# Float32 projections in four tile positions of 64 by 64, with transposes in two halves of 64 rows and a third buffer

### What does this kernel compute?

```python
x = x + window_mixing(group_norm(x))          # 4 x 4 windows through a 16 x 16 linear map
z1 = group_norm(x)                            # [b, 64 channels, 256, 256]
a, b_, c = ln1(z1), ln2(z2), ln3(z3)          # layer norms over the 64 channels
z12 = (a @ l1_w + l1_b) * sigmoid(a @ g1_w + g1_b)
z13 = (a @ l2_w + l2_b) * sigmoid(a @ g2_w + g2_b)
p2 = (b_ @ l3_w + l3_b) * sigmoid(b_ @ g3_w + g3_b)
p3 = (c @ l4_w + l4_b) * sigmoid(c @ g4_w + g4_b)
z = einsum('bikc,bkjc->bijc', p2, z12) + einsum('bikc,bjkc->bjic', p3, z13)
z = sigmoid(a @ g5_w + g5_b) * (ln5(z) @ l5_w + l5_b)
out = x + elu(z)                              # all in float32
```

### Which lines change?

The projections write 64 output partitions each instead of 128, so that a pair takes four products (row half and pixel half) where it took two. From unit 16 of p2 on, in z13 and in p3, a transpose is done as two of 64 rows by 128 columns, pixel half 0 into bank 0 and pixel half 1 into bank 1, so that each unit uses both banks and its transposes wait for the copy of the unit just before. ScalarE copies both banks in one instruction. Those units take three turned buffers in rotation instead of two. In these two loops ScalarE copies unit u + 2 ahead of the sigmoid of unit u. The first half of p2 and the transposes of z12 stay as they were.

```diff
@@ -350,6 +350,16 @@
             kt, i = unit // (UNITS_SET // 2), unit % (UNITS_SET // 2) * 2 * UNIT
             return view(A, kt * C * HALF + i, [[UNIT, 2], [HALF, C], [1, UNIT]])
 
+        def by_halves(unit):
+
+            return unit >= UNITS_SET // 2 and set_of(unit) != Z12
+
+        def turned_ap(unit):
+
+            if unit < UNITS_SET // 2:
+                return aT[unit % 2]
+            return (*aT, Z[:, 3 * NPX:3 * NPX + UNIT * TILE] if set_of(unit) == P2 else g5_out[2])[unit % 3]
+
         def unit_ap(unit, dims):
             return view(S[slot_of[chunk_of(unit)]], unit % CHUNK_UNITS * UNIT * TILE, dims)
 
@@ -534,10 +544,21 @@
                 def turn(unit):
 
                     scaled(pe, unit)
-                    wait(pe, evac, unit - 1)
                     x = unit_ap(unit, [[1, UNIT * TILE]])
+                    if not by_halves(unit):
+                        wait(pe, evac, unit if unit == UNITS_SET else unit - 1)
+                        for t in range(UNIT):
+                            ins = pe.transpose(bank[unit % 2][:, t * P:(t + 1) * P], x[:, t * TILE:(t + 1) * TILE], ident)
+                        ins.then_inc(turned, 1)
+                        return
+                    wait(pe, evac, unit)
                     for t in range(UNIT):
-                        ins = pe.transpose(bank[unit % 2][:, t * P:(t + 1) * P], x[:, t * TILE:(t + 1) * TILE], ident)
+                        for px in range(2):
+                            half_px = slice(px * C, (px + 1) * C)
+                            o = bank[px][:, t * C:(t + 1) * C]
+                            if set_of(unit) == Z13:
+                                o = view(bank[px], t * COLS, [[P, 2], [1, COLS]])
+                            ins = pe.transpose(o, x[half_px, t * TILE:(t + 1) * TILE], ident[half_px, half_px])
                     ins.then_inc(turned, 1)
 
                 def project(unit):
@@ -548,11 +569,11 @@
 
                     wait(pe, lin_r if unit < UNITS_SET // 2 else gated, free)
                     for t in range(UNIT):
-                        for h in range(2):
-                            half_rows = slice(h * C, (h + 1) * C)
-                            x = aT[unit % 2][half_rows, t * P:(t + 1) * P]
+                        for h, px in ((0, 0), (1, 1), (0, 1), (1, 0)):
+                            half_rows, half_px = slice(h * C, (h + 1) * C), slice(px * C, (px + 1) * C)
+                            x = turned_ap(unit)[half_rows, t * P + px * C:t * P + (px + 1) * C]
                             w = view(W_OF[s][half_rows, :], h * C, [[TILE, 2], [1, C]])
-                            o = ps[:, at + h * BANK + t * P:at + h * BANK + (t + 1) * P]
+                            o = ps[half_px, at + h * BANK + t * P:at + h * BANK + (t + 1) * P]
                             ins = pe.matmul(o, x, w, start=True, stop=True)
                     ins.then_inc(proj, 1)
 
@@ -563,11 +584,11 @@
                     pe.wait_ge(evac, UNITS_SET + 8 * (wb + 1))
                     pe.wait_ge(gated, free)
                     for t in range(2):
-                        for h in range(2):
-                            half_rows, parts = slice(h * C, (h + 1) * C), 3 - h
-                            x = zT[wb % 2][half_rows, (m + t) * P:(m + t + 1) * P]
+                        for h, px in ((0, 0), (1, 1), (0, 1), (1, 0)):
+                            half_rows, half_px, parts = slice(h * C, (h + 1) * C), slice(px * C, (px + 1) * C), 3 - h
+                            x = zT[wb % 2][half_rows, (m + t) * P + px * C:(m + t) * P + (px + 1) * C]
                             w = view(W_OF[Z12][half_rows, :], h * C, [[TILE, parts], [1, C]])
-                            o = ps[:, at + h * BANK + t * Z12_TILE:][:, 0:parts * C]
+                            o = ps[half_px, at + h * BANK + t * Z12_TILE:][:, 0:parts * C]
                             ins = pe.matmul(o, x, w, start=True, stop=True)
                     ins.then_inc(proj, 1)
 
@@ -698,16 +719,22 @@
 
                         dst = view(zT[wb % 2], e * UNIT * M, [[P, COLS], [M, UNIT], [1, M]])
                         src = view(bank[unit % 2], 0, [[1, COLS], [P, UNIT], [COLS, M]])
+                    elif not by_halves(unit):
+                        dst, src = turned_ap(unit), bank[unit % 2]
+                        if unit >= 2:
+                            act.wait_ge(proj, unit - 1)
                     else:
-                        dst, src = aT[unit % 2], bank[unit % 2]
+                        dst = view(turned_ap(unit), 0, [[P, UNIT], [C, 2], [1, C]])
+                        src = view(ps, 0, [[C, UNIT], [BANK, 2], [1, C]])
                         if s == Z13:
 
-                            dst = view(dst, 0, [[COLS, UNIT], [P, M], [1, COLS]])
-                            src = view(src, 0, [[P, UNIT], [COLS, M], [1, COLS]])
-                        if unit % UNITS_SET >= 2 or s == P3:
-                            act.wait_ge(proj, slots_of(unit - 2) + 1)
-                        elif s == Z13:
-                            act.wait_ge(g5_st[unit % 2], 16 * g5_stores(unit % 2))
+                            dst, src = turned_ap(unit), view(ps, 0, [[BANK, 2], [1, 2 * P]])
+                        if s == Z13 and unit % UNITS_SET < 3:
+                            act.wait_ge(g5_st[unit % 3], 16 * g5_stores(unit % 3))
+                        else:
+                            act.wait_ge(proj, max(slots_of(unit - 3) + 1, UNITS_SET // 2))
+                        if unit == UNITS_SET // 2:
+                            act.wait_ge(st_Z, 32 * len(X_Z))
                     act.activation(dst, src, ACT.Copy).then_inc(evac, 1)
 
                 def sigmoid(g):
@@ -797,13 +824,13 @@
                         copy_turned(half + m - MIXSLOTS + 2)
 
                 for u in range(half, UNITS_SET):
+                    if u + 2 < UNITS_SET:
+                        copy_turned(u + 2)
                     sigmoid(u)
                     if u == half + 3:
                         root(last_p2)
                         act.wait_ge(gn_var, 2)
                         act.activation(t_a, t_b, ACT.Sqrt).then_inc(gn_root, 1)
-                    if u + 2 < UNITS_SET:
-                        copy_turned(u + 2)
                 for e in range(8):
                     copy_turned(UNITS_SET + e)
                 for wb in range(WB // 2):
@@ -822,9 +849,9 @@
                     act.wait_ge(tri, g + 1)
                     act.activation(group_ap(g), group_sums(g), ACT.Copy).then_inc(z_1, 1)
                 for u in range(Z13 * UNITS_SET, 4 * UNITS_SET):
-                    sigmoid(slots_of(u))
                     if u + 2 < 4 * UNITS_SET:
                         copy_turned(u + 2)
+                    sigmoid(slots_of(u))
 
                 for g in range(NTRI):
                     act.wait_ge(*((z_less, g + 1) if g < LATE_GROUPS else (z_2, g + 1)))
```

### Where does the old version spend its time?

The page is one execution under the profiler, slowest core; times in us unless marked ns, Lnnn a source line. Parts: engine busy times, 40 slices in busy tenths (PEclk is TensorE's granted clock), DMA queues, the critical chain, the costliest instruction groups (busy, mean ns, idle before and its releaser), DMA issues.

```text
span 498.7 us, 9695 instructions; the slowest of 8 cores (484.8 to 498.7 us)
## 1 busy us (share of the span) xinstructions
PE 413.3 (83%) x3472; PEld 323.1 (65%) x3472; DVE 374.1 (75%) x981; ACT 276.1 (55%) x574; POOL 265.3 (53%) x238
## 2 busy tenths in 40 slices
PE   0786564998987878699889899999999998991993
PEld 0365454433333767587667899788888887991892
DVE  2987885788999878388777540489988984799595
ACT  1056462374766475477667633666666664234594
POOL 0699492000633338978988000376878740850397
PEclk9999786798999799799989899999999998997797
DMA  8969993199997444269995100344454405506935
GB/s 225 332 222 286 340 336 129 44 258 354 296 322 247 165 168 171 85 213 305 328 334 193 64 1 1 123 142 162 171 170 170 155 17 114 143 2 163 257 131 207
DMA packets 48599, 94.13 MB, mean 189 GB/s; under 512 B 18724, under 2 KB 35494, under 8 KB 40872
## 3 DMA queue, kind: packets, MB, share of 16 engines
q1 hardware_dynamic: 27304, 72.54, 44.6%
q10 hardware_dynamic: 21248, 20.97, 13.4%
HBM read 68.34 MB, written 25.17 MB: 187 GB/s over the span
## 4 chain that ended last, share of the span: by engine, by line
PE 47%; DVE 14%; POOL 13%; DMA 12%; ACT 7%; issue 4%; ACTq 1%; SPq 1%; POOLq 0%; DVEq 0%
PE ps L556 14%; PE ps L540 10%; PE ps L581 7%; DMA arena<-x 7%; PE ps L571 6%; DVE arena L874 6%; PE ps L626 5%; DMA arena<-z 4%; POOL arena L470 4%; POOL arena L467 4%; POOL arena L491 3%; POOL arena L519 2%; ACT arena L782 2%; DMA arena<-matrices 2%; ACT arena L779 2%
## 5 line engine op out<-in xcount | busy, mean ns | idle before, releaser
L467 POOL TENSOR_TENSOR arena<-arena 128x512 f32<-128x512 f32 x126 | 146.2, 1177 | 177.5 <-DVE arena L892 100.1
L556 PE MATMUL ps<-arena 64*128 64x128 f32 x1536 | 116.4, 294 | 1.7 <-ACT arena L711 1.1
L540 PE MATMUL ps<-arena 128*128 128x128 f32 x512 | 88.6, 301 | 26.2 <-ACT arena L711 15.7
L556 PEld LDWEIGHTS ps<-arena 64*128 64x128 f32 x1536 | 98.2, 196 | 18.7 <-issue 16.2
L719 ACT ACTIVATE arena<-ps 128x512 f32<-128x512 f32 x96 | 57.4, 598 | 70.2 <-PE ps L556 55.2
L937 DVE TENSOR_TENSOR arena<-ps,arena 128x512 f32<-128x512 f32 x80 | 55.0, 688 | 46.8 <-ACT arena L719 45.8
L540 PEld LDWEIGHTS ps<-arena 128*128 128x128 f32 x512 | 58.5, 149 | 47.3 <-issue 25.8
L711 ACT ACTIVATE arena<-ps 128x512 f32<-128x512 f32 x128 | 75.8, 595 | 9.2 <-PE ps L540 9.0
L626 PE MATMUL ps<-arena 128*128 128x512 f32 x128 | 62.8, 636 | 5.5 <-ACT arena L782 5.5
L922 DVE TENSOR_TENSOR arena<-arena 128x512 f32<-128x512 f32 x74 | 65.2, 891 | 0.1
L874 DVE BATCH_NORM_STATS2 arena<-arena 128x6 f32<-128x128 f32 x256 | 54.0, 280 | 11.9 <-DMA arena<-z 11.9
(11 more groups left out here) (113 smaller groups left out, 398.6 us busy)
## 6 DMA issues: line engine op xcount, KB each, us to landing
arena<-z SPq DMA_DIRECT2D x24, 1024.0 KB, 6.9
arena<-x SPq DMA_DIRECT2D x16, 1024.0 KB, 20.7
x_cols<-arena ACTq DMA_DIRECT2D x16, 512.0 KB, 4.6
x_rows<-arena ACTq DMA_DIRECT2D x16, 512.0 KB, 6.4
arena<-x_cols SPq DMA_DIRECT2D x8, 1024.0 KB, 7.6
arena<-x_rows SPq DMA_DIRECT2D x8, 1024.0 KB, 5.2
sg_d<-arena ACTq DMA_DIRECT2D x16, 256.0 KB, 7.3
arena<-x_cols SPq DMA_DIRECT2D x16, 256.0 KB, 6.3
```

What stands on the lines that cost most here:

```text
L467: pool.tensor_tensor(x, x, factor_ap(unit, shift_p, shift_3, shift_x), ALU.add).then_inc(shifted, 1)
L540: ins = pe.transpose(bank[unit % 2][:, t * P:(t + 1) * P], x[:, t * TILE:(t + 1) * TILE], ident)
L556: ins = pe.matmul(o, x, w, start=True, stop=True)
```

### What were the times without the change?

| what | value |
| --- | --- |
| time, median of 3 runs | 501.46 us (500.09 to 501.79) |
| profiled execution: its own time, and its span | 500.51 us, 498.7 us |
| spans of the 8 cores | 484.8 to 498.7 us, clock 0.921 to 0.953 |
| TensorE matmuls, weight loads | 413.3 us busy (83%), 323.1 us (65%) |
| VectorE | 374.1 us (75%) |
| ScalarE | 276.1 us (55%) |
| GpSimd | 265.3 us (53%) |
| projections of p2, z13, p3 (L556) | 1536 records, 116.4 us busy, mean 294 ns |
| projections of z12 (L571) | 512 records, 52.4 us busy, mean 329 ns |
| transposes (L540) | 512 records, 88.6 us busy, mean 301 ns |
| chain that ended last | PE 47%, DVE 14%, POOL 13%, DMA 12%, ACT 7% |

### Did it help?

The edit saved 0.61% of the run time.

The changed kernel takes 497.9 us (median of 20 runs, 494.89 to 502.47); the kernel before took 501.38 us (20 runs) on the same chips. The ratio is 0.9939 with a 95% interval of 0.9911 to 0.9967, so it is faster by 0.6%: 3.1 us by the ratio and 3.5 us between the medians, where 6.5 were predicted. Runs in which one half of the chip's cores was slowed are left out of the ratio, but not of the medians.

The account below looks back on a forecast made before the run. The prediction took TensorE to set the pace in z13 and p3, with VectorE right behind capping the gain; 64 units give 6 to 10 us, so 501.5 minus about 6.5 gives 495.0 us, range 485.0 to 515.0.

Parts of the forecast that it names:

- TensorE's projections set the pace in z13 and p3: In the 64 units of z13 and p3 between 312 and 420 us, TensorE's projections follow one another 1.68 us apart.
- the streaming of the projections would stay the same: Projections: 32 records over four positions instead of sixteen over two row halves, same moving columns, staying near 1.0 to 1.1 us.
- transposes and turns would save 0.15 to 0.25 us per unit: In z13 and p3, transposes streaming 64 columns and no turn from 128 rows to 64 save 0.15 to 0.25 us per unit.
- VectorE would let only 0.14 us per unit through: VectorE, busy 41.28 of 45.00 us or 1.54 us per unit, lets at most 0.14 us per unit through, slightly more in p3.
- 64 units give 6 to 10 us: Total gain over the units of z13 and p3; about 6.5 us after some is lost to waits on loads.
- milder rival: A fixed cost per record gives 505 to 515 us; no chance of its own, slower by over 0.3% had 0.37.
- z12 and p2's second half would give nothing: No gain counted in z12, where GpSimd is busy 48.27 of 55 us beside TensorE's 49.51, nor in p2's second half.

### Why the direction was right and the size was not

The main cause of the measured outcome: transposes in halves, with the smaller turn between forms, and a quicker start of the projections took 0.25 us off each of the 64 units of z13 and p3 (1.68 to 1.43 us), about 16 us. Most of it was given back, because the projections in four positions doubled TensorE's instructions, and TensorE repeatedly stood still until the next packet of them had been loaded. The changed kernel kept 3.5 us (501.38 to 497.9). With the projections back in two positions (64 rows by 128 columns, as before the change) and all else as changed, it took 488.67 us, 2.7% under the kernel before.

- **That TensorE's projections set the pace in z13 and p3** was right: one projection followed the other every 1.68 us, and shortening the unit shortened the stage (105.6 to 101.5 us).
- **That the streaming of the projections would stay the same** was right. The four positions run side by side: four records start together every 0.109 us, where pairs started every 0.112 us, eight times per unit in both. Each position still sees eight records of 128 columns.
- **That transposes and turns would save 0.15 to 0.25 us per unit** was right. From the first transpose to the first projection record it was 0.58 us and became 0.39 us, 0.19 us less. Whole transposes started 0.11 us apart, four per unit; those in halves start in pairs 0.06 us apart once under way, four pairs, and their records take 0.46 us instead of 0.66. The other 0.06 us of the 0.25 us are the projection's, most of it at its start: the second group follows the first after 0.160 instead of 0.213 us. Four positions alone on the kernel before gave the same 0.06 us of a unit, and that kernel took 498.6 us (ratio 0.9947). Whole transposes and two positions, with only the third buffer and ScalarE's order of the change, left the unit at 1.68 us and the kernel at 501.14 us (ratio 0.9967). Weight loads take 0.133 us instead of 0.188; that this is the reason is likely, but not shown. The Trainium skill, "TensorEngine Tiling (Array Packing)", Tiling Modes, states that changing the tiling mode, and not just the tile, drains the array; the traces agree: with transposes and projections both of 64 by 128 the projection starts 0.29 us after the first transpose, and with projections of 64 by 64 0.39 us after it, for the same 0.46 us of transposes. So beside transposes in halves the four positions lose more on the turn than they gain at the start: in the kernel that used both kinds in turn, a unit took 1.36 us with two positions and 1.43 us with four.
- **That VectorE would let only 0.14 us per unit through** was wrong. The prediction took its 41.28 us busy in 45 us as a floor of 1.54 us per unit; but its scale takes 0.68 to 0.94 us and more, by how much of GpSimd's work falls on it, and it kept up with a unit every 1.43 to 1.47 us. At 1.45 us it does become the limit: with the projections in two positions it was busy 44.41 of 45 us. Without this false floor, 0.15 to 0.25 us per unit would have been 10 to 16 us of forecast gain instead of 6 to 10 us. It offset part of the loss that the forecast lacked (next point). So it is luck, two errors of opposite sign, that the forecast of 495.0 us lies only 2.9 us from the measured 497.9 us.
- **The step that failed is the sum, "64 units give 6 to 10 us" less a little for waits on loads, 6.5 us in all.** It had no term for the instructions. The prediction's milder rival, 505 to 515 us, named a fixed cost per record, and none is there: the groups start on time. What is there comes in holes, in which TensorE stands idle at issue, with no semaphore to wait for: 47 in z13 and p3 on the eight cores, about one for every ten units, of up to 2.8 us, together 5.6 us per core. Of the 16 us only 4.1 arrived (105.6 to 101.5 us). Adding up by how much units exceeded 1.43 us, per core: units with a hole 7.7 us (the hole, and what was slower around it), units with a wait for VectorE 1.2 us, with one for ScalarE 0.8 us, and units without any of these but partly at the lower of TensorE's two clock levels (1.2 GHz) 1.4 us. Six of eight cores had such a stretch there (mean granted clock 0.97 or 0.98), where the kernel before had none; so had two of eight cores with z12 alone in two positions, and none in the other kernels. One trace each doesn't show whether the clock belongs to the change.
- **That z12 and p2's second half would give nothing** was right for the gain. They have 3.5 and 2.4 us of gaps per core that they did not have before. With z12 alone back in two positions its gaps went, but neither the stage's time nor the kernel's (496.68 us, its interval overlapping that of the changed kernel) shows that they had cost anything.

How the gaps are tied to the loading: the changed kernel issues 56 weight loads and matmuls per us in z13 and p3, and loads them in packets of 16 KB. The 19 packets more than before stand for 4736 more records, 249 each. The 47 holes in z13 and p3 begin at only 12 places of the program, and these lie whole multiples of about 250 weight loads and matmuls apart: the holes sit where one packet ends and the next begins. Of these holes 41 were longer than 0.4 us, and the records after them started 2.2 to 2.9 us, median 2.33 us, after the start of an instruction packet, whatever the length of the gap. In the kernels with fewer gaps the same distance holds (median 2.32 us over nine gaps with every second unit in two positions). So in a hole TensorE waits for a packet that comes too late. In z13 and p3, with the form of 64 by 64 still in half the units and 44 instructions per us, the gaps fell from 5.6 to 0.9 us, which shows that they go with the rate and not with the change of form. But the rate is not all. z12 has 30 weight loads and matmuls per us on average, in bursts and while the DMA engines are busier (0.81 against 0.48 of the time), and still has 3.5 us of gaps. What decides when a packet is asked for was not tried, and stays open.

### What carries over to other kernels?

Tile positions pay by the columns that each position must stream: cutting the stationary side from 128 to 64 columns doubles the products and leaves the streaming time as it was, while cutting the rows of a transpose also halves its moving columns. In this kernel the split of the products even cost TensorE 0.07 us per unit once the transposes were in halves. Count instructions per microsecond of TensorE before splitting products: in z13 and p3 a rate of 33 to 44 left gaps of 0.3 to 0.9 us, and 56 left 5.6 us in 101. These are no safe limits, as z12 had 3.5 us of gaps at 30 on average. When "issue" stands in the chain and the hole lies inside a run of products of one line, look at the instruction queue (q8 on the page) before looking for a semaphore.

### What did the runs show of the hardware?

- Four positions of 64 by 64 ran side by side for float32 products of 128 columns: 32 records of a unit in eight groups, 0.109 us apart, at the full granted clock; two positions of 64 by 128 needed 0.112 us per pair.
- After a hole at issue TensorE went on about 2.3 us after the start of a 16 KB instruction packet (medians 2.3 to 2.4 us), in every kernel that had such holes. The holes lay about 250 weight loads and matmuls apart, or a multiple of it, which is one packet.
- Going from transposes of 64 by 128 to projections of 64 by 64 took 0.1 us more than staying with 64 by 128 (0.39 against 0.29 us from the first transpose to the first projection record).
- The page counted TensorE busy for 116.4 us in the projections with 1536 records and with 3072. So the busy share did not tell how many positions worked, nor how many records there were.
